# Identity matmuls in TensorE's idle places, a last output half kept on chip, and a new order of the streams

### What is the reference?

```python
x = x + 0.5 * ffn(layernorm(x))
x = x + attention(layernorm(x))        # q, k: 16 content + 32 rotary values a head
x = x + 0.5 * ffn(layernorm(x))
# ffn: y = x W^T + b + sum over the top 2 of 8 experts of gate_e * (x A_e^T) B_e^T
# attention: kv and q through ranks 64 and 128, causal softmax, out @ W_o
```

### What does the change do?

Identity matmuls (step "warm", letters D and d) are put into TensorE's list: in the head among the first jobs, and in the tail among the steps of the last job. They multiply the identity by itself into a bank of mx_b and nobody reads the result. The last quad's second output half goes from o_f straight to lane 1's aoc. The other 192 rows come from DRAM in two loads, and the last job's wo begins with its products of the first 128 rows, which wait only for their own load. Large parts of every engine's list are new; the lines of TensorE's list below are its first and last ones.

```diff
 ORDER = {
     "PE": (
...
+        "DDDDDDDDDDDDDDDDDDDDDDDDDDDDDDDJJJJDDDDDDDDDDPDPDPDPDDjjjjJDJJjDjjJJDJJPjjPjPJjPDPDPDDDDDDDDDDDDDDPDPJPJ"
...
+        "SXXSSXXSSXVXXSSXXSSXXSSXSXSXSVXXSSSSFSSSVSSSSSSSSSVSSSSSSSVSSSSSSSSVSSSJJSSSSSVSSJJSSJJSSSSSVSSSSJSJJVdd"
+        "ddddddddddddddddddddddddjjddddddddddddddddddddddjjjjdddddddddddddddddddjdjj",
...
+        "D": [("warm", 0)] * order_of("PE").count("D"),
+        "d": [("warm", 1)] * order_of("PE").count("d"),
...
@@ ao_load, SyncE
-                    sp.wait_ge(ao_out, 64 * (2 * (NQ * b + NQ - 1) + half + 1))
+                    sp.wait_ge(ao_out, 64 * (2 * (NQ * b + NQ - 1) + half + 1 - LANE[n]))
                     if LANE[n]:
                         sp.wait_ge(pv_done, NV * QUADS)
+                        cols = slice(GT * P * half, GT * P * (half + 1))
+                        sp.dma_start(own.aoc[:, 0, :], ao_d[b][0:P, cols]).then_inc(ao_early, 16)
+                        sp.dma_start(own.aoc[0:P - HQ * DV, 1, :], ao_d[b][P:D - HQ * DV, cols]).then_inc(own.ao_in, 16)
+                        continue
...
@@ ao, SyncE
+                        if g == QUADS - 1 and half:
+                            sp.dma_start(lanes[1].aoc[row - P:row - P + DV, 1, :],
+                                         o_f[32 * a:32 * a + DV, :]).then_inc(lanes[1].ao_in, 16)
+                            continue
...
@@ job, TensorE
-                    if k == 0:
+                    late = n == NJ - 1
+                    if late and k == 0:
+                        pe.wait_ge(ao_early, 16)
+                        for tk in range(GT):
+                            c = D * (tk % 2)
+                            nc.tensor.matmul(wj_of(n, f"wo{tk // 2}")[:, c:c + D], aoc[:, 0, P * tk:P * tk + P],
+                                             wo_s[:, 0, :], start=(tk % 2 == 0), stop=False)
+                        pe.wait_ge(own.ao_in, 16 * (HQ + 1))
+                    elif k == 0:
...
-                        for kk in range(KD):
+                        for kk in range(late, KD):
...
+                elif name == "warm":
+                    if g:
+                        pe.wait_ge(mx_done, NM * QUADS)
+                    nc.tensor.matmul(mx_b[:, 1, 0:P], ident[:, :], ident[:, :], start=True, stop=True)
```

More of the change, by code:

```diff
@@ L144 @@
     "PE": (
[L145 to L179, removed]
@@ L180 @@
-        "FXSXSSXSXVXSXSXSXSXSXJSXXSJXXSSJXXSSVXXSSXSXSXSXSXVXXSSXXSSXXSSXSXSVXSSXSSXFXSXXXSSXXVSSXXSSXSXSSXSXSVXS"
-        "XSSXSXSSFXXSVXSXSXSXSXSXSXSSXVXXSSXXSSXXSSXXSSXVXXSSXXSSXXSSXSXSXSVXXSSSSFSSSVSSSSSSSSSVSSSSSSSVSSSSSSSS"
-        "VSSSJJSSSSSVSSJJSSJJSSSSSVSSSSJSJJVjjjjjjjjj",
+        "DDDDDDDDDDDDDDDDDDDDDDDDDDDDDDDJJJJDDDDDDDDDDPDPDPDPDDjjjjJDJJjDjjJJDJJPjjPjPJjPDPDPDDDDDDDDDDDDDDPDPJPJ"
+        "JjPJPDPXXPXPXXXPXXJXPXJXXPJXXPXXPFPXXXXXXXXXPXXPJXJXXSSXXSSXXSSPXXSSXXSXSXSVXXPXSSXPXSXSSXXXPXXXXXXXVXXF"
@@ new lines @@
+        "XPXXPXXXJXFXSSXPXXSSXJXXSSXPXSXSXPSXXSVXXSSJXXSSXPXXSSSXSXVXXSSXPXSXSPSJXSXSJSXSJXSSXJFSSXXPSXXVSSXXVSSX"
+        "XPSXSXPSXSXPSXSXVSSXXPSSXXSSXXSSFXXSSXXPSXSXJXSVXSXSJXXSSJXXSSVXXSSXPXXSSPJXSXSXJSXSJXXSSJXXSSVXSSXVFSSX"
+        "XJSSXXPSSXXPSSXXVSSXXPSSXXSSXSXSPSXSVSXSXPSSXXFJSXSXVXSXSPXXSSJXSXSJXXSSVXXSSPXXSSXPXSXSXPXXSSXVXXSSPXXS"
+        "SPXXSSJXSSXPSSXXSSXXSSXVSSFXXVSXSXJSXSXJSXSXPSXSXVSFSXXJSSXXPSSXXSSXVXSXSSXSXSXSXSXVXXSSXSXSXSSXSXSVXXSS"
+        "XJXSSXJXSSXJXXSSJXXSSVSFSXXSPSSXXJSXSXVXSXSJXXSSJXXSSPXSXSVXSXSPSXSXSSXXSFSXXSPXXSSXVXSSXPXXSSXJXSXSJXSX"
@@ new lines @@
+        "SJXXSSXJXXSSXVXXVXSXSXPSSXJXSSJXSSXJFSSXXVSSXXPSSXXPSSXXVSSXXPSSXXPSSXPSSXXSSPSSXXSSXSXSXSXSXVXSFXSVXSXS"
+        "PXXSSJXSXSJXSXSXJXXSSXJXXSSXVXXVXSXSXPSSXJXSSJXSSXJFSSXXVSSXXSSXSSXXVSSXXSJSXSXJSXSXJSXSXJSFSXXVSSXXPSSX"
+        "XJSSXXPSXSXPSXSXJXSXSVXXSSJXXSSVXXSSPXXSSXPXSXSPSXSXJSSJXSXSJXXSSJXSSXVFSSXXVSSXXSPSXXSPXSXSJXSXSJXXSSJX"
+        "XSSVSXSPSSVFXXSSXPXXSSXPXXSSXVXSXSPXXSSXVXXSSPXXSSJXSXSJXSXSXJXXSSXJXSXSPXSXSVXXSSVFSSXXSSXXSSXSSXXVSSXX"
+        "JSSXJXSXSJXSXSVXSSXSSXSXSFSXSXSXSVXXSSJJXXSSXJXXSJXXSSPXXSSPXXJSSXXPSXSXJXXSJXXVXXVSSXXPSSXXPSSJFJSSXJSS"
@@ new lines @@
+        "XXJSSXXPSSXVSSXXPSSXXVSSXXJSSPXSXSJXSSXJFSSXXVSSXXPSSXXPSXSXPXSXSVXSXSPXXSSVXXSSXSXSJSXSXJSSXJXXSSXJXXSS"
+        "VXXSSPXXSSVXXSSJXSSPXSSXJFSSXXJSXXSVXXSSXSSXSXSSXSVXXSSJSSXJXSSXXFJXXSSXJXXSSXPXSXSXPXSXSJXXSSPXXSSXJXXV"
+        "JXSXSXVXSXSPXSXSXPSXSXPSSJJXSSXJSSXXJFSSXXVSSXXPSSXPSSXXVSSXXJSSXJSXSXJSSXVSSPSSVFXXSSXPXXSSXPXXSSVXXSSP"
+        "XXSSVXXSSSSXXPXXSSXJXSSXXJSSXXJXSXSJXXSSPXSXSVXXSSVSFSXXSSSXSXVXSXSJXSXSJXXSSJXXSSVXXSSSXSXSSXSSXXFVSSXX"
+        "SSJXJXSSXXJXXSJXXSSXPXSXSPXXJSSXXPSXSXJXXSJXXVXXVSSXXPSSXXPSSJFJSSXJSSXXJSSXXPSSXVSSXXPSSXXVSSXXJSSPXSXS"
@@ new lines @@
+        "JXSSXJFSSXXVSSXXPSSXXPSXSXPXSXSVXSXSPXXSSVXXSSXSXSJSXSXJSSXJXXSSXJXXSSVXXSSPXXSSVXXSSJXSSPXSSXJFSSXXJSXX"
+        "SVXXSSXSSXSXSSXSVXXSSJSSXJXSSXXFJXXSSXJXXSSXPXSXSXPXSXSJXXSSPXXSSXJXXVJXSXSXVXSXSPXSXSXPSXSXPSSJJXSSXJSS"
+        "XXJFSSXXVSSXXPSSXPSSXXVSSXXJSSXJSXSXJSSXVSSPSSVFXXSSXPXXSSXPXXSSVXXSSPXXSSVXXSSSSXXPXXSSXJXSSXXJSSXXJXSX"
+        "SJXXSSPXSXSVXXSSVSFSXXSSSXSXVXSXSJXSXSJXXSSJXXSSVXXSSSXSXSSXSSXXFVSSXXSSJXJXSSXXJXXSJXXSSXPXSXSPXXJSSXXP"
+        "SXSXJXXSJXXVXXVSSXXPSSXXPSSJFJSSXJSSXXJSSXXPSSXVSSXXPSSXXVSSXXJSSPXSXSJXSSXJFSSXXVSSXXPSSXXPSXSXPXSXSVXS"
@@ new lines @@
+        "XSPXXSSVXXSSXSXSJSXSXJSSXJXXSSXJXXSSVXXSSPXXSSVXXSSJXSSPXSSXJFSSXXJSXXSVXXSSXSSXSXSSXSVXXSSJSSXJXSSXXFJX"
+        "XSSXJXXSSXPXSXSXPXSXSJXXSSPXXSSXJXXVJXSXSXVXSXSPXSXSXPSXSXPSSJJXSSXJSSXXJFSSXXVSSXXPSSXPSSXXVSSXXJSSXJSX"
+        "SXJSSXVSSPSSVFXXSSXPXXSSXPXXSSVXXSSPXXSSVXXSSSSXXPXXSSXJXSSXXJSSXXJXSXSJXXSSPXSXSVXXSSVSFSXXSSSXSXVXSXSJ"
+        "XSXSJXXSSJXXSSVXXSSSXSXSSXSSXXFVSSXXSSJXJXSSXXJXXSJXXSSXPXSXSPXXJSSXXPSXSXJXXSJXXVXXVSSXXPSSXXPSSJFJSSXJ"
+        "SSXXJSSXXPSSXVSSXXPSSXXVSSXXJSSPXSXSJXSSXJFSSXXVSSXXPSSXXPSXSXPXSXSVXSXSPXXSSVXXSSXSXSJSXSXJSSXJXXSSXJXX"
@@ new lines @@
+        "SSVXXSSPXXSSVXXSSJXSSPXSSXJFSSXXJSXXSVXXSSXSSXSXSSXSVXXSSJSSXJXSSXXFJXXSSXJXXSSXPXSXSXPXSXSJXXSSPXXSSXJX"
+        "XVJXSXSXVXSXSPXSXSXPSXSXPSSJJXSSXJSSXXJFSSXXVSSXXPSSXPSSXXVSSXXJSSXJSXSXJSSXVSSPSSVFXXSSXPXXSSXPXXSSVXXS"
+        "SPXXSSVXXSSSSXXPXXSSXJXSSXXJSSXXJXSXSJXXSSPXSXSVXXSSVSFSXXSSSXSXVXSXSJXSXSJXXSSJXXSSVXXSSSXSXSSXSSXXFVSS"
+        "XXSSJXJXSSXXJXXSJXXSSXPXSXSPXXJSSXXPSXSXJXXSJXXVXXVSSXXPSSXXPSSJFJSSXJSSXXJSSXXPSSXVSSXXPSSXXVSSXXJSSPXS"
+        "XSJXSSXJFSSXXVSSXXPSSXXPSXSXPXSXSVXSXSPXXSSVXXSSXSXSJSXSXJSSXJXXSSXJXXSSVXXSSPXXSSVXXSSJXSSPXSSXJFSSXXJS"
@@ new lines @@
+        "XXSVXXSSXSSXSXSSXSVXXSSJSSXJXSSXXFJXXSSXJXXSSXPXSXSXPXSXSJXXSSPXXSSXJXXVJXSXSXVXSXSPXSXSXPSXSXPSSJJXSSXJ"
+        "SSXXJFSSXXVSSXXPSSXPSSXXVSSXXJSSXJSXSXJSSXVSSPSSVFXXSSXPXXSSXPXXSSXVXSXSPXXSSXVXXSSPXXSSXPXSXSXSSXJXXSSJ"
+        "XXSSVXXSSXSSXVXSSXSXSFXSSSSXXVSXXSJSXXSJXSXSJXSXSJXXSSVXSSXSSXXFSSXVXSXSXSXSXSXSXSXJSXSXJXXSJXXSSVXXSSXS"
+        "XSXVXXSSXJXXSSJXXSSSXSXSVSSFXXSSXXSSXXSVSXSXJSXXSJSXSXJSXSXJXSSXVSFSXXSSSXXSVXSXSXSXSXSXSJXXSSJXXSSJXXSS"
+        "VXXSSXSXSXVXXSSXXSSXXSSXSXSXSVXXSSXSSXXFSXXSSXXVSSXXSSXSXSSXSXSVXXSSXSSXSSXXFSVXXSSXSXSXSXSXSXSXVXXSSXXS"
@@ L191 @@
         "EECEEEECEEJEEJEEJEEJHJEEEECEEJEEEEEEEEEEEEEEEJEEJEEJEEJEEEECEEJEECEECEEEEEEHEEEECEECEECEEJEEJEEJEEHEEJEE"
[L192 to L205, removed]
+        "JEEECEECEEJEEEEEEEECEEEECEECEEEEHEECEECEEJEEJEEJEEJEECHEEJEEEEEEEEEEEEJEEEEEEEEEEEEEEEEEEJJEEJEJEECEECJE"
@@ new lines @@
+        "ECEHEEEECEECEEJJEEJEEJEECEEJEEHEECEEJEECEEEEEEEECEECEECEEEEEEHEEEEJEECJEEJEEJEEJEECEEEEJEECEEEEHEEEEEEEE"
+        "EEEEJEEJEEJEEJEECEECEEJEECEEHEEEECEECEECEEJJEEJEEJEEHJEECEECEEEEJEEEEEEEECEEEECEECEEEEEEHEECEECEEJEEJEEJ"
+        "EEJEEHEECJEEEEEEEEEEJEEEEEEEEEEEEEEEEEEJJEEJEJEECEECJEECEHEEEECEECEEJJEEJEEJEECEEJEEHEECEEJEECEEEEEEEECE"
+        "ECEECEEEEEEHEEEEJEECJEEJEEJEEJEECEEEEJEECEEEEHEEEEEEEEEEEEJEEJEEJEEJEECEECEEJEECEEHEEEECEECEECEEJJEEJEEJ"
+        "EEHJEECEECEEEEJEEEEEEEECEEEECEECEEEEEEHEECEECEEJEEJEEJEEJEEHEECJEEEEEEEEEEJEEEEEEEEEEEEEEEEEEJJEEJEJEECE"
@@ new lines @@
+        "ECJEECEHEEEECEECEEJJEEJEEJEECEEJEEHEECEEJEECEEEEEEEECEECEECEEEEEEHEEEEJEECJEEJEEJEEJEECEEEEJEECEEEEHEEEE"
+        "EEEEEEEEJEEJEEJEEJEECEECEEJEECEEHEEEECEECEECEEJJEEJEEJEEHJEECEECEEEEJEEEEEEEECEEEECEECEEEEEEHEECEECEEJEE"
+        "JEEJEEJEEHEECJEEEEEEEEEEJEEEEEEEEEEEEEEEEEEJJEEJEJEECEECJEECEHEEEECEECEEJJEEJEEJEECEEJEEHEECEEJEECEEEEEE"
+        "EECEECEECEEEEEEHEEEEJEECJEEJEEJEEJEECEEEEJEECEEEEHEEEEEEEEEEEEJEEJEEJEEJEECEECEEJEECEEHEEEECEECEECEEJJEE"
+        "JEEJEEHJEECEECEEEEJEEEEEEEECEEEECEECEEEEEEHEECEECEEJEEJEEJEEJEEHEECJEEEEEEEEEEJEEEEEEEEEEEEEEEEEEJJEEJEJ"
@@ L206 @@
+        "EECEECJEECEHEEEECEECEEJJEEJEEJEECEEJEEHEECEEJEECEEEEEEEECEECEECEEEEEEHEEEEJEECJEEJEEJEEJEECEEEEJEECEEEEH"
+        "EEEEEEEEEEEEJEEJEEJEEJEECEECEEJEECEEHEEEECEECEECEEJJEEJEEJEEHJEECEECEEEEJEEEEEEEECEEEECEECEEEEHEECEECEEC"
+        "EEEEEEHEEEEEEEEEEEEEEEEJEEJEEJEEJEEJEEEEEEEEEEEEEJEEEEEEEEEEEEEEEEEEEEEEEEEEEJEEJEEJEEJEEJEEEEEEEEEEEEJE"
```

(37 more changed lines are left out.)

31 lines of the change are left out of this document (20 added, 11 removed).

### Where does the old version spend its time?

One profiled execution on the slowest core, in us unless ns is written; L12 is line 12 of the kernel. 1 busy time (PEld: TensorE's weight loads), 2 busy tenths in 40 slices (PEclk: granted clock), 3 DMA queues, 4 the chain that ended last, 5 costly groups with the idle time before them and its releaser, 6 DMA issues.

```text
span 1967.9 us, 32231 instructions
## 1 busy us (share of the span) xinstructions
PE 1883.3 (96%) x10832; PEld 1313.5 (67%) x10832; DVE 1428.7 (73%) x4570; ACT 1017.2 (52%) x2125; POOL 854.4 (43%) x912
## 2 busy tenths in 40 slices
...
GB/s 103 190 184 158 164 191 152 155 186 167 172 178 131 177 155 184 167 159 158 162 177 146 162 199 158 158 156 161 159 175 192 152 146 178 174 154 121 113 33 46
DMA packets 169813, 307.60 MB, mean 156 GB/s; under 512 B 15088, under 2 KB 33776, under 8 KB 169648
## 3 DMA queue, kind: packets, MB, share of 16 engines
...
## 4 chain that ended last, share of the span: by engine, by line
PE 81%; DVE 7%; DMA 6%; ACT 2%; issue 2%; POOL 1%; SPq 1%; POOLq 0%; DVEq 0%
PE mx_b L788 14%; PE st_b L756 14%; PE st_b L758 12%; PE o_b L776 12%; PE tp_b L824 5%; DMA st<-k_scratch 4%; PE tp_b L821 4%; PE wj_b L713 4%; PE wj_b L700 3%; PE wj_b L682 3%; PE wj_b L693 2%; PE wj_b L715 2%; DVE mx_b L975 1%; PE wj_b L722 1%; PE wj_b L728 1%
## 5 line engine op out<-in xcount | busy, mean ns | idle before, releaser
L861 ACT ACTIVATE probs<-st_b 128x512 f32<-128x512 f32 (+3 forms) x1536 | 700.4, 489 | 569.3 <-PE st_b L758 519.5
L975 DVE CUSTOM_DVE_ANT_0 mx_b<-mx_b,tri 128x256 f32<-128x256 f32 (+3 forms) x1024 | 511.0, 515 | 118.9 <-PE mx_b L788 114.7
L756 PE MATMUL st_b<-st 97*128 97x512 f32 (+2 forms) x1536 | 578.7, 381 | 7.1 <-ACT probs L861 4.7
L788 PE MATMUL mx_b<-st 96*128 96x256 f32 (+2 forms) x1536 | 554.3, 406 | 19.2 <-DVE mx_s L975 8.1
L758 PE MATMUL st_b<-st,k_st 96*128 96x512 f32 (+2 forms) x1536 | 531.8, 350 | 0.0
L978 DVE TENSOR_REDUCE mx_s<-mx_b 128x1 f32<-128x512 f32 (+1 forms) x512 | 333.8, 652 | 137.3 <-PE mx_b L788 132.0
L788 PEld LDWEIGHTS mx_b<-st 96*128 96x128 f32 x1536 | 279.6, 192 | 203.7 <-issue 107.3
L1176 POOL TENSOR_SCALAR_AFFINE_SELECT probs<-probs 128x512 f32<-128x512 f32 x256 | 166.7, 658 | 529.7 <-ACT probs L861 529.7
L756 PEld LDWEIGHTS st_b<-st 97*128 97x128 f32 x1536 | 291.9, 190 | 105.5 <-ACT probs L861 39.8
L758 PEld LDWEIGHTS st_b<-st,k_st 96*128 96x128 f32 x1536 | 294.2, 192 | 30.1 <-issue 9.1
L776 PE MATMUL o_b<-probs,v_s 128*17 128x512 f32 (+3 forms) x3072 | 287.2, 492 | 0.9 <-POOL probs L1176 0.9
(11 more groups left out here) (192 smaller groups left out, 2281.6 us busy)
## 6 DMA issues: line engine op xcount, KB each, us to landing
st<-q_scratch SPq DMA_DIRECT2D x128, 384.0 KB, 5.8
st<-k_scratch SPq DMA_DIRECT2D x128, 384.0 KB, 8.6
k_st<-k_scratch SPq DMA_DIRECT2D x128, 384.0 KB, 8.7
...
ao_scratch<-o_f SPq DMA_DIRECT2D x256, 32.0 KB, 1.9
```

The costliest lines, as they stand in the source:

```text
L756: nc.tensor.matmul(dst, k1_st[u][0:SHIFT + 1, a, P * j:P * j + P], q_st[u][0:SHIFT + 1, a, q0:q0 + w], start=True, stop=False)
L788: nc.tensor.matmul(mx_b[:, m % 2, 0:w], q_st[u][0:SHIFT, a, P * i:P * i + P], k1_st[u][0:SHIFT, a, k0:k0 + w], start=True, stop=True).then ...
L861: nc.scalar.activation(probs[:, a, PLACE[s]:PLACE[s] + n], st_b[:, a % 2, HALF - n:HALF], ACT.Exp, scale=SCALE).then_inc(exp_done, 1)
L975: nc.vector.tensor_tensor_reduce(src, src, tri[:, HALF - n:HALF], 1.0, NEG, ALU.add, ALU.max, dst).then_inc(mx_done, 1)
```

### How long did it take before?

| what | value |
|---|---|
| median of 3 runs | 1967.87 us (1966.32 to 1969.43) |
| profiled execution | 1969.61 us, span 1967.9 us |
| TensorE busy | 1883.3 us, 96% of the span |
| VectorE, ScalarE, GpSimd busy | 73%, 52%, 43% |
| mean granted TensorE clock | 0.978 |

### Faster or slower?

New time over old: 0.9965, so close to no change.

The changed kernel takes 1961.1 us (median of 18 runs, 1954.87 to 1969.25), the kernel before 1968.65 us in the same series (18 runs). The ratio is 0.9965, with a 95% interval from 0.9952 to 0.9977: 6.9 us faster, 4.5 to 9.4.

A forecast was written before the change was run, and what follows sets the result against it. TensorE was taken to bound the body, so fillers could shorten only the two ends, where it idles and its clock falls: 1967.9 - 9.5 (end) - 3 (start) = 1955.4, said as 1956 us, range 1945 to 1967.

The forecast's parts named there:

- The end: Last job's tail: data 2 us earlier, wo's products 2.5 us saved, later steps some 5 us; together -9.5 us.
- Data 2 us earlier: Before wo: dropping the last 64 rows' DRAM trip brings data 2 us earlier, not 3.8, as other loads stand behind four transfers.
- The later small products: After wo: identity matmuls keep the clock up, so transposes, low-rank products, gate transposes and last products lose some 5 us.
- Wo's products: Last job's wo: half remain behind the data, sixteen take 3.4 us at the speed before idling; 2.5 us saved of 5.4.
- The shorter way of the data: Before wo: last 64 output rows skip the trip through DRAM, so the data is there an estimated 2 us earlier.
- The start: First transposes, low-rank products and second lane: 3 to 4 us, about 3 reaching attention's stores; lost if 31 slow fillers overrun.
- The body: Between the two ends: TensorE is busy, only the new order can move it; put at zero, plus or minus 6 us.
- strongest way to slower: Body: the new order costs TensorE half a microsecond in each of 32 quads, 16 us, ending near 1972 us.

### Why the forecast came out near, and where it was off

The forecast was 1956 us with a range from 1945 to 1967, 12 us faster; the kernel takes 1961.1 us and is 6.9 us faster (4.5 to 9.4). Direction and cause were right, the sum was too large.

**Main cause: identity matmuls keep TensorE at 2.4 GHz where it used to idle and fall to 1.2 GHz, above all in the last job.** The stage from the last product with v to the last feed-forward product took 40.4 us before and 32.4 us after. Taking the identity matmuls of the tail out of the changed kernel, and nothing else, gave 40.3 us; putting them alone into the kernel before gave 35.6 us and made that kernel 7.0 us faster (4.3 to 9.6). In the five profiles with identity matmuls in the tail the stage took 31.2 to 35.6 us, in the three without them 40.3 to 42.2.

**The end, forecast -9.5 us, measured -8.0 us.** Data 2 us earlier: it was 1.6. The later small products 5 us: it was 4.7. Wo's products 2.5 us: it was 1.7, and this is the term with the largest miss. By the forecast's own figure all sixteen records take 3.4 us at the speed before the idle time, which saves 2.0 of 5.4 us; the rest counted on half of them running ahead of the data. The forecast had seen that the "early" loads stand behind the four transfers of the last output half, yet counted on early products all the same. In the profile all sixteen records follow the load in a row, 3.7 us. Putting the loads first in the list won 1.3 us of the stage, not more: they then took 5.7 us to land in place of 3.0, beside two 512 KB transfers that are the likely reason.

**The shorter way of the data, forecast as a gain by itself.** Without the identity matmuls of the tail it brought the data 1.3 us earlier, and the stage was as long as before: the clock rose later within wo's products, which took 6.5 us in place of 5.4. This is one profile. With the new order alone, where the data came no earlier, they took 6.7 us, so a gain of 1.3 us without the identity matmuls is neither shown nor ruled out.

**The start, forecast -3 us, measured -2.5 us, but in another place.** The forecast put it on the first job's transposes and low-rank products. There, in the profiled pair, the 31 identity matmuls overran by 1.1 us, as it had warned, and only 0.4 us were left; by 47 us of the span even that was 0.1. The gain of this pair came between 62 and 72 us: before, TensorE waits there for the rotary work of the other engines and the granted clock is 0.50; in the changed kernel it is 1.00, and the rotary products take 1.1 us in place of 2.06 a pair. Without the identity matmuls of the head the clock fell to 0.50 there again, and the first transpose of attention outputs came at 148.5 us, against 144.5 in the changed kernel and 147.1 before. All three profiled kernels with these identity matmuls had it between 142.8 and 144.5 us, all five without them between 147.0 and 148.9.

The place that the forecast named is not empty, though, and that 2.5 us lies so near to 3 is in part luck. Without these identity matmuls the clock also falls between 18 and 28 us, and for how long differs: the first job's latent products began at 41.2 to 43.5 us in the five profiles without them, at 40.7 to 41.2 us in the three with them, and the kernel before had the earliest of the five. Over the eight profiles the first transpose of attention outputs comes 4.2 us earlier with them on average.

**The body, forecast at zero, plus or minus 6 us.** The new order alone came to 1.0004 of the time before (0.9989 to 1.0019). The forecast's strongest way to slower, half a microsecond for each quad, is thereby ruled out: it would have been 1.008.

**What stays open.** End and start together give 10.5 us in the profiles, less 0.4 us that the last store took longer, and the measured gain is 6.9. In the profiled pair the body gave back 1.8 us (a lead of 2.5 us at the first transpose of attention outputs, 0.7 at the last). The same instructions, from the first of these transposes to the last, took 1769.1, 1769.7, 1776.4, 1777.6 and 1779.7 us in the five profiles with the new order, so a share of this size cannot be told from the spread of runs. That the clock falls in the gap ahead of wo in some runs (below) may also take up to 1.7 us from the mean gain; no run shows how often it does.

The whole times don't add up to the stages either. The changed kernel without the identity matmuls of its tail was only 3.6 us slower by the medians, where its stage was 7.9 us longer, and the tail's change alone gave as much as the whole change. With intervals of some 2.5 us to either side of each gain, the runs don't tell how much of the 6.9 us the head gave. And the kernel with the loads first ran all its four times below every run of the changed kernel, by a gain that in its profile lay ahead of the last stage, where the two don't differ; the cause stays open.
